# Third and fourth layer of a conditional residual network: from tiles sorted by expert to four batches side by side in 32-wide TensorE tiles

## The chip, the cores and the metric

One core of one Trainium2 chip runs the kernel. The metric is the device time of one execution in microseconds (us), lower is better. Everything is fp32.

## What is computed

The input is `x` of 32 batches x 32 tokens x 128 features, and `cond` of 32 x 8, one weight per batch and expert. Four layers are added to their own input, one after another. Cut to what matters:

```python
x = x + (x @ W_base.T + b_base + 2 * sum_e cond[b,e] * (x @ As[e].T) @ Bs[e].T)      # layer 1
x = x + sum over the top 2 experts of w[b,e] * mlp_e(x)  +  mlp_shared(x)             # layer 2, gelu(x@gate) * (x@up) @ down, inner width 512
w_bot = sum_g cond[b,g] * (weight[g] * mask)                                          # layer 3: one 128x128 matrix for each batch
x = x + x @ w_bot[b].T + bias
e = argmax(cond[b])                                                                   # layer 4: one expert for each batch
x = x + (silu(x @ W_up[e].T + b_up[e]) * (x @ W_gate[e].T + b_gate[e])) @ W_down[e].T + b_down[e]   # inner width 256
```

## The kernel before, in words

Activations lie transposed: features on the 128 partitions, the 1024 tokens along the columns (`x1`, `x2`, `x3`, `x4`). The program is written by hand, one instruction stream for each engine, with semaphores between them; the order of the streams is the order of the work.

**Start (layer 1, routing).** TensorE forms layer 1 (L779 to L792). VectorE finds the two best experts of each batch and builds tables: which batch goes to which slot of which tile, and each tile's expert (L513 to L603). Every table has two parts, one for the second layer (22 tiles of four batches, 88 slots, `S1`) and one for the fourth (14 tiles, 56 slots, `S3`). The ranks and counts come from two small matmuls (L786, L787), the slot offsets from another (L822), and the weights of the slots from L649, L650 and the matmul L863. Beside this, TensorE runs the shared MLP (L801, L804, L811), ScalarE its gelu (L370) and VectorE its product (L554).

**Second layer.** 22 tiles of four batches (128 columns), two in flight (`u` = 0, 1). GpSimd gathers the four batches (L311), VectorE and ScalarE copy the expert's weights into a fixed place (L615, L378), TensorE multiplies gate, up and down with 4 x 128x128 matmuls each (L832, L838, L847), ScalarE applies gelu (L391), VectorE forms the product (L622) and adds the result to the batches' places in `x2` (L637). TensorE's stream is `step(i)`: gate and up of one tile, down of the other.

**Third layer.** It has two ways. For the first 6 batches ScalarE scales the 8 masked matrices by the batch's weights (L358) and GpSimd sums them (L298, L301), early, beside the shared MLP; then one matmul for each batch (L887). For the other 26 batches VectorE scales the columns of `x2` by each expert's weights (L689) and TensorE accumulates 8 matmuls over them, in three parts of 10, 12 and 4 batches (L897). VectorE adds bias and residual (L697).

**Fourth layer.** 14 tiles of four batches of one expert each. Batches are gathered by GpSimd, ScalarE and VectorE (L334, L437, L747), TensorE multiplies (L913 for up and gate, L922 for down), ScalarE applies silu (L446), VectorE the product (L724) and the sum (L733), and ScalarE copies each batch's columns to its place in `x4` (L454). The weights of the 14 tiles are loaded on SyncE's queue during the second layer (L276). One DMA writes the whole result at the end (L282).

Two pieces say most of what the change replaces, TensorE's loop of the third layer and its order in the fourth:

```python
            for q in range(1, NQ):
                width = (PARTS[q + 1] - PARTS[q]) * S
                for g in range(E):
                    n = (q - 1) * E + g
                    pe.wait_ge(xs_ready, n + 1)
                    mm(x3_banks[q][:, 0:width], mw[:, g, :], xs[n % NXS][:, 0:width], start=(g == 0), stop=(g == E - 1)
...
            for t in range(1, N3):
                up_gate3(t)
                down3(t - 1)
```

Of the kernel before, what the change touches and what calls it, by code (L numbers as in the profile page):

```python
# [18 lines left out]
P = 128  # L19
# [6 lines left out]
N3 = (B + E * (GB - 1)) // GB  # L26
S1, S3 = N1 * GB, N3 * GB
# [4 lines left out]
BU3, BG3, BD3 = range(3 * I3, 3 * I3 + 2 * C3 + 1, C3)  # L32
W3 = BD3 + 1
ROW1 = 2 * GB + 4
LEVELS = E.bit_length() - 2
NK = B // GB


PARTS = (0, 6, 16, 28, B)
NQ, QB = len(PARTS) - 1, PARTS[1]  # L40
QT = S * max(hi - lo for lo, hi in zip(PARTS, PARTS[1:]))
NXS = 6
LATE = 2 * C1 - 1

# [17 lines left out]
SM, NSM = columns([("cond_er", B), ("cond_bc", E * B), ("b_base", 1), ("b_mix", 1)])  # L62
# [24 lines left out]
def build(nc, lead_d, cst_d, small_d, shared_d, l2w_d, expert_d, l3w_d, out_d):  # L87
# [7 lines left out]
    with ctx:  # L95
# [16 lines left out]
        l2w = sb("l2w_sb", [P, (E + 1) * P])  # L112
        exw = sb("expert_sb", [P, E, W1])
        l3w = sb("l3w_sb", [P, N3, W3])
# [10 lines left out]
        x3 = sb("x3", [P, NB * S])  # L125
        x4 = sb("x4", [P, NB * S])
# [5 lines left out]
        xg3 = sb("xg3", [P, N3, TT])  # L132
        ysum = [sb(f"ysum{u}", [P, TT]) for u in range(3)]
        mw = sb("mw", [P, E, P])
        terms = [sb(f"terms{n}", [P, E, P]) for n in range(2)]
        wsum = sb("wsum", [P, QB, P])
        xs = [sb(f"xs{n}", [P, QT]) for n in range(NXS)]
        zeros = sb("zeros", [P, HT // 2])

# [6 lines left out]
        sel = sb("sel", [B, 2, E])  # L146
# [12 lines left out]
        cnt = sb("cnt", [B, 2 * E])  # L159
        ctmp = sb("ctmp", [B, 2 * E, NK])  # L160
        nt = sb("nt", [B, 2, E])
        cumt = sb("cumt", [B, 2, E, E])
        cum = sb("cum", [B, 2, E])
        st = sb("st", [B, 2, E])
        st4 = sb("st4", [B, 2, E])
        pos = sb("pos", [B, 2, E])
        eq = sb("eq", [B, S1 + S3, E])
        mt = sb("mt", [B, S1 + S3])
        mb = sb("mb", [B, S1 + S3])
        offf = sb("offf", [1, S1 + S3])  # L170
        le = sb("le", [1, N1 + N3, E])
        ef = sb("ef", [1, N1 + N3])
        ec = sb("ec", [1, N1 + N3])
        tab_off = sb("tab_off", [1, S1 + S3], i32)
        tab_e = sb("tab_e", [1, N1 + N3], i32)
# [13 lines left out]
        x3_banks = pm + py  # L189
        RANK, COUNT, SLOT = 0, 2 * E, 4 * E  # L190
# [4 lines left out]
        in_sh, in_l2, in_l3 = sem("in_sh"), sem("in_l2"), sem("in_l3")  # L195
# [10 lines left out]
        x2_ready, mw_ready = sem("x2_ready"), sem("mw_ready")  # L206
# [5 lines left out]
        terms_ready, wsum_step, wsum_ready = sem("terms_ready"), sem("wsum_step"), sem("wsum_ready")  # L212
        xs_ready, xs_used, x3_done, x3_ready = sem("xs_ready"), sem("xs_used"), sem("x3_done"), sem("x3_ready")

        up3_done, gate3_done = pair("up3_done"), pair("gate3_done")
        silu_done, h3_ready = [pair(f"silu_done{c}") for c in range(C3)], [pair(f"h3_ready{c}") for c in range(C3)]

        xg3_first, xg3_second, xg3_ready = sem("xg3_first"), sem("xg3_second"), sem("xg3_ready")
        y3_done, y3_ready, y3_spread = pair("y3_done"), pair("y3_ready"), pair("y3_spread")
        y3_added = sem("y3_added")  # L220
# [3 lines left out]
        LAST1, LAST3 = N1 // 2 - 1, N3 // 2 - 1  # L224
# [31 lines left out]
        @block.sync  # L256
        def _(sp):

            sp.dma_start(lead[:, 0:HT + P], lead_d[:, 0:HT + P]).then_inc(in_x[0], 16)
            sp.dma_start(cst[:], cst_d).then_inc(in_cst, 16)  # L260
            sp.dma_start(lead[:, HT + P:], lead_d[:, HT + P:]).then_inc(in_x[1], 16)
            sp.dma_start(small[:], small_d).then_inc(in_small, 16)
            sp.dma_start(l2w[:], l2w_d).then_inc(in_l2, 16)
            sp.dma_start(shw[:], shared_d).then_inc(in_sh, 16)
            for e in range(E):
                sp.dma_start(exw[:, e, :], expert_d[e]).then_inc(in_ex[e], 16)

            for e in range(E):
                sp.wait_ge(in_ex[e], 16)
                sp.sem_inc(ex_there, 1)  # L270

            regs = registers(sp, "expert3", 1)
            sp.wait_ge(tabs_ready, TABLES)
            with sp.Fori(0, N3) as t:
                e = load(sp, regs, tab_e[0:1, ds(t + N1, 1)], EXPERT)[0]
                sp.dma_start(l3w[:, ds(t, 1), :].rearrange("p o n -> p (o n)"),  # L276
                             l3w_d[ds(e, 1)].rearrange("o p n -> p (o n)")).then_inc(in_l3, 16)

            for u in range(2):
                sp.wait_ge(y3_spread[u], GB * LAST3)  # L280
            sp.wait_ge(y3_added, 2 * GB)
            sp.dma_start(out_d, x4[:, 0:T]).then_inc(out_sent, 16)  # L282
            sp.wait_ge(out_sent, 16)

        @block.gpsimd
        def _(pool):
# [3 lines left out]
            nc.gpsimd.memset(x3[:, T:], 0.0).then_inc(pads_set, 1)  # L290


            def sum_terms(b):
                pool.wait_ge(terms_ready, (b + 1) * E)
                rest, step = E // 2, b * LEVELS
                while rest > 1:
                    some = terms[b % 2][:, 0:rest, :]
                    nc.gpsimd.tensor_tensor(some, some, terms[b % 2][:, rest:2 * rest, :], ALU.add).then_inc(wsum_step, 1)  # L298
                    rest, step = rest // 2, step + 1
                    pool.wait_ge(wsum_step, step)  # L300
                nc.gpsimd.tensor_tensor(wsum[:, b, :], terms[b % 2][:, 0, :], terms[b % 2][:, 1, :], ALU.add  # L301
                                        ).then_inc(wsum_ready, 1)
# [11 lines left out]
            for b in range(QB - 2):  # L314
                sum_terms(b)
            pool.wait_ge(tabs_ready, TABLES)
            pool.wait_ge(pads_set, 3)
            pool.wait_ge(x1_ready, 2)
            gather(0, load(pool, regs, slots(0), TOKEN))
            for b in range(QB - 2, QB):  # L320
                sum_terms(b)
            gather(1, load(pool, regs, slots(1), TOKEN))

            pool.load(regs, slots(2))
            for i in range(2, LAST1):
# [5 lines left out]
            def gather3(i, offs):  # L331
                for u in range(2):
                    for j in range(GB):
                        nc.gpsimd.tensor_copy(xg3[:, ds(i * 2 + u, 1), j * S:(j + 1) * S].rearrange("p o n -> p (o n)"),  # L334
                                              x3[:, ds(offs[u * GB + j], S)]).then_inc(xg3_ready, 1)

            pool.load(regs, slots(N1 // 2 + 1))
            pool.wait_ge(x3_ready, NQ)
            for i in range(1, LAST3):
                gather3(i, values(pool, regs, TOKEN))  # L340
                pool.load(regs, slots(i + (N1 // 2 + 1)))
            gather3(LAST3, values(pool, regs, TOKEN))

        @block.scalar
        def _(act):
# [7 lines left out]
            def scale_terms(lo, hi):  # L353
                for n in range(lo, hi):
                    b, g = n // E, n % E
                    if b >= 2 and g == 0:
                        act.wait_ge(wsum_ready, b - 1)
                    nc.scalar.activation(terms[b % 2][:, g, :], mw[:, g, :], ACT.Copy,  # L358
                                         scale=sm("cond_bc")[:, g * B + b:g * B + b + 1]).then_inc(terms_ready, 1)


            act.wait_ge(in_small, 16)
            act.wait_ge(mw_ready, 2)
            scale_terms(0, E)
            some = -(-(QB - 1) * E // LATE)
            for n in range(LATE):
# [4 lines left out]
                scale_terms(E + n * some, min(E + (n + 1) * some, QB * E))  # L371


            regs = registers(act, "table", 4 * GB)
# [57 lines left out]
            offs = load(act, regs[0:2 * GB], slots(N1 // 2), TOKEN)  # L432
            act.wait_ge(x3_ready, NQ)
            act.wait_ge(pads_set, 3)
            for u in range(2):
                for j in range(GB // 2, GB):
                    nc.scalar.copy(xg3[:, u, j * S:(j + 1) * S], x3[:, ds(offs[u * GB + j], S)]  # L437
                                   ).then_inc(xg3_second, 1)


            def silu(u, i):
                act.wait_ge(up3_done[u], i + 1)
                for c in range(C3):
                    past(act, h3_ready[c][u], i)
# [5 lines left out]
            def spread(u, i, offs, sums):  # L450

                act.wait_ge(y3_ready[u], i + 1)
                for j in range(GB):
                    nc.scalar.copy(x4[:, ds(offs[j], S)], sums[:, j * S:(j + 1) * S]).then_inc(y3_spread[u], 1)  # L454
# [524 lines left out]
```

## Time and profile before

| what | value |
|---|---|
| median of 3 runs | 136.19 us (135.71 to 136.32) |
| the profiled execution: its own time | 135.55 us |
| the profiled execution: span from first to last instruction | 133.2 us |
| TensorE busy | 123.9 us, 93% of the span |
| VectorE, ScalarE, GpSimd busy | 93.5, 77.8, 40.3 us |
| mean granted TensorE clock | 0.996 of full speed |
| DMA | 14.86 MB, mean 112 GB/s |

The profile's span is 2.35 us shorter than the same execution's device time. In the rows PE is the matmul side of TensorE and PEld its weight loads, DVE is VectorE, ACT ScalarE, POOL GpSimd, SP SyncE; a "q" behind a name is that engine's sequencer or DMA queue. A matmul of fp32 stands in the trace as two matmul instructions with a weight load each, so "x8" is four matmuls of the program.

### The profile page before, as it was taken

How to read it: one execution, taken by the hardware profiler on the slowest of the kernel's cores; microseconds unless marked ns; L12 is line 12 of the kernel's file. 1: busy time of each engine (PE TensorE's matmuls, PEld its weight loads, DVE VectorE, ACT ScalarE, POOL GpSimd, SP SyncE). 2: the span in 40 equal slices, each digit the busy share in tenths (PEclk: the TensorE clock that was granted, in tenths of full speed). 3: DMA queues.
4: the chain of work that ended last, by engine and by line, in shares of the span. 5: the costliest groups of instructions: out<-in, count | busy, mean ns of one | idle time of the engine just before them, and what ended most of it. 6: DMA issues, size and time to landing. Idle time of an engine off the chain costs nothing.

```text
span 133.2 us, 3288 instructions
## 1 busy us (share of the span) xinstructions
PE 123.9 (93%) x830; PEld 101.0 (76%) x830; DVE 93.5 (70%) x277; ACT 77.8 (58%) x208; POOL 40.3 (30%) x161
## 2 busy tenths in 40 slices
PE   6999989999699999999999999999999979999950
PEld 5343424336599999999999999998676669999940
DVE  1685999979967676767575766675799657485860
ACT  3519988785637666676666676751600025696760
POOL 4003799359903211321132113200000037740000
PEclk9999999999999999999999999999999999999998
DMA  4999999038999810000000000000000000000003
GB/s 133 318 398 424 428 422 419 39 95 270 283 336 340 315 39 2 0 0 5 2 0 0 2 7 0 0 0 5 2 0 0 0 0 7 0 2 0 0 2 160
DMA packets 4098, 14.86 MB, mean 112 GB/s; under 512 B 464, under 2 KB 624, under 8 KB 4080
## 3 DMA queue, kind: packets, MB, share of 16 engines
q1 hardware_dynamic: 4080, 14.66, 29.7%
q8 instruction: 6, 0.10, 0.3%
q14 instruction: 12, 0.10, 0.2%
HBM read 14.13 MB, written 0.52 MB: 110 GB/s over the span
## 4 chain that ended last, share of the span: by engine, by line
PE 82%; DVE 10%; issue 2%; DVEq 1%; ACT 1%; ACTq 0%
PE py L847 15%; PE pg L832 13%; PE pu L838 13%; PE py L897 5%; PE pg L913 5%; PE pu L913 4%; PE py L922 4%; PE pm L897 3%; PE pg L801 3%; PE pu L804 3%; PE py L811 2%; PE pu L775 2%; PE pg L779 2%; DVE wt L615 2%; DVE hb L554 2%
## 5 line engine op out<-in xcount | busy, mean ns | idle before, releaser
L378 ACT COPY wt<-expert_sb 128x512 f32 x44 | 26.9, 618 | 16.5 <-PE pu L838 9.0
L311 POOL COPY xg<-x 128x32 f32 x88 | 14.5, 211 | 41.5 <-PE pu L838 37.7
L847 PE MATMUL py<-hb,wt 128*128 128x128 f32 x176 | 23.4, 276 | 0.5 <-DVE hb L622 0.5
L832 PE MATMUL pg<-xg,wt 128*128 128x128 f32 x176 | 23.3, 275 | 0.2 <-DVE wt L615 0.2
L838 PE MATMUL pu<-xg,wt 128*128 128x128 f32 x176 | 23.3, 275 | 0.0
L622 DVE TENSOR_TENSOR hb<-pu,gl 128x512 f32<-128x512 f32 x22 | 15.1, 691 | 10.2 <-PE pu L838 9.8
L832 PEld LDWEIGHTS pg<-xg,wt 128*128 128x128 f32 x176 | 21.4, 192 | 1.0 <-issue 1.0
L847 PEld LDWEIGHTS py<-hb,wt 128*128 128x128 f32 x176 | 21.4, 192 | 0.7 <-DVE hb L622 0.6
L637 DVE SCALAR_TENSOR_TENSOR x<-py,wslot,x 128x32 f32 x88 | 16.1, 243 | 8.1 <-PE py L847 8.0
L838 PEld LDWEIGHTS pu<-xg,wt 128*128 128x128 f32 x176 | 21.4, 192 | 0.0
L358 ACT ACTIVATE terms<-mw,small_sb 128x128 f32<-128x128 f32 x48 | 14.9, 390 | 3.8 <-DVE mw L541 3.2
L298 POOL TENSOR_TENSOR terms<-terms 128x512 f32<-128x512 f32 (+1 forms) x12 | 12.5, 1041 | 11.1 <-ACT terms L358 10.6
L391 ACT ACTIVATE gl<-pg 128x512 f32<-128x512 f32 x22 | 13.1, 597 | 4.3 <-PE pg L832 3.9
L334 POOL COPY xg<-x 128x32 f32 x48 | 7.7, 212 | 24.7 <-DVE x L697 22.5
L615 DVE COPY wt<-expert_sb 128x512 f32 x22 | 11.6, 531 | 0.4 <-issue 0.4
L724 DVE SCALAR_TENSOR_TENSOR hb<-pu,l3w_sb,gl 128x128 f32<-128x128 f32 x28 | 8.5, 346 | 4.1 <-PE pu L913 2.3
L446 ACT ACTIVATE gl<-pg,l3w_sb 128x128 f32<-128x128 f32 x28 | 8.7, 363 | 4.0 <-PE pg L913 3.8
L689 DVE TENSOR_TENSOR xs<-x,small_sb 128x320 f32<-128x320 f32 (+2 forms) x24 | 9.2, 440 | 1.2 <-PE py L897 1.1
L913 PE MATMUL pg<-xg,l3w_sb 128*128 128x128 f32 x56 | 8.6, 276 | 1.0 <-DVE xg L747 1.0
L922 PE MATMUL py<-hb,l3w_sb 128*128 128x128 f32 x56 | 8.8, 279 | 0.2 <-DVE hb L724 0.2
L913 PE MATMUL pu<-xg,l3w_sb 128*128 128x128 f32 x56 | 8.5, 275 | 0.0
L454 ACT COPY x<-ysum 128x32 f32 x48 | 6.8, 218 | 2.6 <-issue 2.5
(111 smaller groups left out, 145.9 us busy)
## 6 DMA issues: line engine op xcount, KB each, us to landing
expert_sb<-expert_dram SPq DMA_DIRECT2D x8, 768.0 KB, 12.3
l3w_sb<-l3w_dram SPq DMA_DIRECT2D x14, 386.5 KB, 4.2
shared_sb<-shared_dram SPq DMA_DIRECT2D x1, 768.0 KB, 6.9
l2w_sb<-l2w_dram SPq DMA_DIRECT2D x1, 576.0 KB, 5.5
out_dram<-x SPq DMA_DIRECT2D x1, 512.0 KB, 2.7
lead_sb<-lead_dram SPq DMA_DIRECT2D x1, 384.0 KB, 3.9
lead_sb<-lead_dram SPq DMA_DIRECT2D x1, 320.0 KB, 2.9
small_sb<-small_dram SPq DMA_DIRECT2D x1, 145.0 KB, 4.4
```

What stands on the lines that cost most here:

```text
L311: nc.gpsimd.tensor_copy(xg[u][:, j * S:(j + 1) * S], x1[:, ds(offs[u * GB + j], S)]).then_inc(xg_ready[u], 1)
L358: nc.scalar.activation(terms[b % 2][:, g, :], mw[:, g, :], ACT.Copy, scale=sm("cond_bc")[:, g * B + b:g * B + b + 1]).then_inc(terms_ready, 1)
L378: return nc.scalar.copy(wt[u][:, lo:lo + I1], exw[:, ds(e, 1), lo:lo + I1].rearrange("p o n -> p (o n)"))
L391: nc.scalar.activation(gl[u][:], pg[u][:], ACT.Gelu_apprx_tanh).then_inc(gelu_done[u], 1)
L615: V.tensor_copy(wt[u][:, 0:I1], exw[:, ds(e, 1), 0:I1].rearrange("p o n -> p (o n)")).then_inc(wg_ready[u], 1)
L622: V.tensor_tensor(hb[u][:], pu[u][:], gl[u][:], ALU.mult).then_inc(h_ready[u], 1)
L637: V.scalar_tensor_tensor(x2[:, ds(offs[j], S)], py[u][:, j * S:(j + 1) * S], wslot[:, s:s + 1], x2[:, ds(offs[j], S)], ALU.mult, ALU.add). ...
L832: last = mm(pg[u][:, c * TT:(c + 1) * TT], wt[u][:, c * P:(c + 1) * P], xg[u][:], start=True, stop=True)
L838: last = mm(pu[u][:, c * TT:(c + 1) * TT], wt[u][:, I1 + c * P:I1 + (c + 1) * P], xg[u][:], start=True, stop=True)
L847: last = mm(py[u][:, 0:TT], wt[u][:, 2 * I1 + c * P:2 * I1 + (c + 1) * P], hb[u][:, c * TT:(c + 1) * TT], start=(c == 0), stop=(c == C1 - 1))
L913: last = mm(result[:, c * TT:(c + 1) * TT], l3w[:, t, lo + c * P:lo + (c + 1) * P], xg3[:, t, :], start=True, stop=True)
L922: last = mm(py[u][:, 0:TT], l3w[:, t, 2 * I3 + c * P:2 * I3 + (c + 1) * P], hb[u][:, c * TT:(c + 1) * TT], start=(c == 0), stop=(c == C3 - 1))
```

## The change

The third and fourth layer no longer sort batches into tiles. Batches go in their own order, four at a time (a group, `q` = 0 to 7), token-major: each batch has 32 token rows, and the four batches of a group lie on partitions 0-31, 32-63, 64-95 and 96-127 of one PSUM bank. Each batch is its own matmul whose stationary operand is 32 columns wide, so it uses a 32-column strip of the array.

* The 32 mixed matrices are formed by TensorE during the second layer: `mix(n)`, n = 0 to 3, after the iterations 1 to 4, each 8 matmuls with 32 rows, 32 columns and 512 moving columns. VectorE adds an identity (the residual) while it takes them out of PSUM; 8 DMAs write them to DRAM, 4 read them back transposed.
* A group then takes: `project2` (4 matmuls of 128 columns), a bias added by VectorE, a 128x128 transpose, a copy by ScalarE, `up_gate3` (4 matmuls of 512 columns), biases by VectorE, silu by ScalarE, the product by GpSimd, two transposes, a copy by ScalarE, `down3` (8 matmuls of 128 columns), the sum by VectorE and an output DMA of 64 KB for the group.
* The fourth layer's weights are loaded for each of the 32 batches (384 KB each) in four parts of 8: the first early, the second after the mixing, the third and fourth into the place of the second layer's expert weights once these were last used. 32 bias loads of 80 KB are new.
* The tables' second part (56 slots, 14 tiles) is gone, and L649 and L650 move from after the last gate weight copy to between the shared products 2, 3 and 4. VectorE's masking (L541), ScalarE's L358 and GpSimd's L298 and L301 are gone; GpSimd masks with two products of 128x512.
* SyncE raises `ex_there` (the sign that the second layer's expert weights have come) behind the first 8 of the new weight loads.

The diff, cut to its core:

```diff
+            def write_planes(pair_of_r):
+                sp.wait_ge(plane_ready, 4 * (pair_of_r + 1))
...
+            sp.wait_ge(tab3_ready, 1)
+            e = experts3(0)
+            load_weights(0, e)
+            for n in range(E):
                 sp.wait_ge(in_ex[n], 16)
                 sp.sem_inc(ex_there, 1)
...
+            load_biases(0, e)
+            write_planes(0)
+            e = experts3(1)
+            load_biases(1, e)
+            read_planes(0)
+            write_planes(1)
+            e = experts3(2)
+            load_biases(2, e)
+            read_planes(1)
+            sp.wait_ge(mix_done, 2 * GB)
+            e = experts3(1)
+            load_weights(1, e)
...
+            for q in range(NG):
+                sp.wait_ge(x4_ready, q + 1)
+                sp.dma_start(out_d[q * P:(q + 1) * P, :], b3[:, q, 2 * I3:]).then_inc(out_sent, 16)
...
+            pool.wait_ge(in_l2, 16 * 2)
+            for c in range(2):
+                cols = slice(c * 512, (c + 1) * 512)
+                nc.gpsimd.tensor_tensor(lm[:, cols], lm[:, cols], mask[:, cols], ALU.mult).then_inc(masked, 1)
...
+            def add_bias_y(q):
+                pool.wait_ge(x3n_ready, q + 1)
+                nc.gpsimd.tensor_tensor(b3[:, q, 2 * I3:], x3n[q % 2][:], b3[:, q, 2 * I3:], ALU.add).then_inc(x3b_ready, 1)
+            def mult3(q):
+                pool.wait_ge(silu_ready, q + 1)
+                pool.wait_ge(ug_ready, q + 1)
+                past(pool, ht_done, max(q - 1, 0))
+                nc.gpsimd.tensor_tensor(h3[q % 2], sl[q % 2], ug[q % 2][:, I3:], ALU.mult).then_inc(h3_ready, 1)
...
+            turn(0)
+            for q in range(NG):
+                if q + 1 < NG:
+                    turn(q + 1)
+                if q:
+                    turn_hidden(q - 1)
+                silu(q)
+            turn_hidden(NG - 1)
...
+                if MIX <= i < MIX + GB:
+                    n = i - MIX
+                    dve.wait_ge(in_wide, 16)
+                    dve.wait_ge(mix_done, 2 * n + 2)
+                    for rr in range(2):
+                        r, half = n // 2 * 2 + rr, n % 2
+                        V.scalar_tensor_tensor(planes[:, r * QW + half * 512:r * QW + (half + 1) * 512], diag,
+                                               diag_at[:, 2 * r + half:2 * r + half + 1], pm[rr][:],
+                                               ALU.is_equal, ALU.add).then_inc(plane_ready, 1)
...
+            for q in range(NG):
+                add_bias3(q)
+                if q + 2 < NG:
+                    keep_x3(q + 2)
+                if q >= 2:
+                    finish3(q - 2)
...
+            def mix(n):
...
+                for j in range(GB):
+                    for rr in range(2):
+                        r, half = n // 2 * 2 + rr, n % 2
+                        rows = slice(r * S, (r + 1) * S)
+                        last = mm(pm[rr][j * B:(j + 1) * B, :], sm("cond_mix")[rows, j * B:(j + 1) * B],
+                                  lm[rows, half * 512:(half + 1) * 512], start=True, stop=True)
...
+                down(1, i)
+                if MIX <= i < MIX + GB:
+                    mix(i - MIX)
...
+            def project2(q):
...
+                for j in range(GB):
+                    b = q * GB + j
+                    last = mm(pm[q % 2][j * S:(j + 1) * S, 0:P], x2[:, b * S:(b + 1) * S], wmix[:, b, :],
+                              start=True, stop=True)
...
+            def up_gate3(q):
...
+                for j in range(GB):
+                    b = q * GB + j
+                    last = mm(pg[q % 2][j * S:(j + 1) * S, :], x3t[:, b * S:(b + 1) * S], w3(b, 0, 2 * I3),
+                              start=True, stop=True)
...
+            def down3(q):
...
+                for c in range(C3):
+                    for j in range(GB):
+                        b = q * GB + j
+                        last = mm(py[q % 2][j * S:(j + 1) * S, 0:P], ht[q % 2][:, c * P + j * S:c * P + (j + 1) * S],
+                                  w3(b, 2 * I3 + c * P, P), start=(c == 0), stop=(c == C3 - 1))
...
+            for q in range(NG):
+                up_gate3(q)
+                if q + 1 < NG:
+                    if q == 0:
+                        pe.wait_ge(x2_ready, 3)
+                    turn(q + 1)
+                if q + 2 < NG:
+                    project2(q + 2)
+                if q >= 2:
+                    down3(q - 2)
+                if q >= 1:
+                    turn_hidden(q - 1)
+            down3(NG - 2)
+            turn_hidden(NG - 1)
+            down3(NG - 1)
```

## Rows read from the trace of the kernel before

**Rows 1.** The page: span, and busy time of each engine.

```profile
span 133.2 us, 3288 instructions
PE 123.9 (93%) x830; PEld 101.0 (76%) x830; DVE 93.5 (70%) x277; ACT 77.8 (58%) x208; POOL 40.3 (30%) x161
```

**Rows 2.** Stages: start:end, length, busy us (instructions) by engine, clock, DMA.

```profile
core 0: us, PE busy (x) PEld busy (x) DVE busy (x) ACT busy (x) POOL busy (x), PEclk, DMA share, GB/s
10.72:36.88 26.16, 23.77 (x79) 11.57 (x79) 22.96 (x46) 21.21 (x60) 18.98 (x34) 1.00 0.77 294
36.88:92.74 55.86, 55.86 (x497) 55.72 (x498) 37.69 (x125) 35.46 (x58) 11.96 (x72) 1.00 0.18 62
92.74:108.92 16.18, 15.19 (x68) 10.20 (x66) 13.32 (x38) 2.58 (x7) 0.26 (x2) 1.00 0.00 1
108.92:126.94 18.02, 18.02 (x158) 17.80 (x159) 11.65 (x39) 12.19 (x63) 7.44 (x47) 1.00 0.01 2
```

**Rows 3.** Chain of waits, second layer's start: start us, length us, what.

```profile
23.77 0.33 PE pm L822 x2
24.11 1.06 PE pg L801 x2
25.16 0.86 PE pu L804 x2
...
33.68 1.34 DVE wpick L649
...
35.13 0.89 DVEq L653
...
36.13 0.70 DVE hb L622
...
36.88 1.16 PE py L847 x8
38.04 0.89 PE pg L832 x8
```

**Rows 4.** Chain of waits, third layer.

```profile
90.75 2.00 PE py L847 x16
92.74 0.86 PE pg L875 x2
93.60 0.86 PE pu L876 x2
...
100.97 6.96 PE py L897 x32
```

**Rows 5.** Timeline: start us, us, engine, instruction; waits in brackets.

```profile
8.52 0.23 PE L786 MATMUL pm<-sel,cst_sb 32*32 32x16 f32 x2
...
8.60 0.21 PE L787 MATMUL pm<-sel,ones 32*32 32x16 f32 x2
...
12.05 2.08 POOL L298 TENSOR_TENSOR terms<-terms 128x512 f32<-128x512 f32 x2 [9.88 <-ACT terms L358]
...
12.86 0.69 DVE L554 TENSOR_TENSOR hb<-pu,gl 128x512 f32<-128x512 f32 x1 [1.35 <-PE pu L804]
...
29.72 1.64 ACT L378 COPY wt<-expert_sb 128x512 f32 x3
...
33.89 1.06 PE L838 MATMUL pu<-xg,wt 128*128 128x128 f32 x8
...
94.26 1.28 ACT L429 ACT_TABLE_LOAD   x1
```

**Rows 6.** Groups of instructions by shape: busy us, mean ns | idle before.

```profile
L391 ACT ACTIVATE gl<-pg 128x512 f32<-128x512 f32 x22 | 13.1, 597 | 4.3 <-PE pg L832 3.9
L378 ACT COPY wt<-expert_sb 128x512 f32 x44 | 26.9, 618 | 16.5 <-PE pu L838 9.0 <-PE py L847 6.2
L446 ACT ACTIVATE gl<-pg,l3w_sb 128x128 f32<-128x128 f32 x28 | 8.7, 363 | 4.0 <-PE pg L913 3.8
L454 ACT COPY x<-ysum 128x32 f32 x48 | 6.8, 218 | 2.6 <-issue 2.5
L298 POOL TENSOR_TENSOR terms<-terms 128x512 f32<-128x512 f32 x6 | 8.0, 1333 | 10.6 <-ACT terms L358 10.6
L298 POOL TENSOR_TENSOR terms<-terms 128x256 f32<-128x256 f32 x6 | 4.5, 749 | 0.5
L554 DVE TENSOR_TENSOR hb<-pu,gl 128x512 f32<-128x512 f32 x7 | 4.8, 686 | 2.2 <-PE pu L804 2.1
L733 DVE SCALAR_TENSOR_TENSOR ysum<-py,l3w_sb,xg 128x128 f32<-128x128 f32 x12 | 4.2, 348 | 2.8 <-ACT x L454 2.3
```

**Rows 7.** DMA: a timeline row of the queue, then issues by size and landing time.

```profile
27.91 13.64 SPq L276 DMA_DIRECT2D l3w_sb<-l3w_dram  x12
...
cst_sb<-cst_dram SPq DMA_DIRECT2D x1, 54.8 KB, 2.8
```

More of the change, by code:

```diff
@@ L31 @@
 W1 = 3 * I1
-BU3, BG3, BD3 = range(3 * I3, 3 * I3 + 2 * C3 + 1, C3)
-W3 = BD3 + 1
+W3 = 3 * I3
+WB3 = 2 * I3 + P
 ROW1 = 2 * GB + 4
-LEVELS = E.bit_length() - 2
 NK = B // GB
[L39 to L42, printed above, removed]
+NG = B // GB
+TS = S // GB
+QW = TS * D
 LATE = 2 * C1 - 1
+MIX = 1
 WARM = 3
@@ L273, in _ @@
[L273 to L282, printed above, removed]
@@ L283, in _, with experts3 @@
-            sp.wait_ge(out_sent, 16)
+            sp.dma_start(lm, l2w_d).then_inc(in_l2, 16)
+            sp.dma_start(mask, mask_d).then_inc(in_l2, 16)
+            for e in range(2, E):
+                sp.dma_start(exw[:, e, :], expert_d[e]).then_inc(in_ex[e], 16)
+            sp.dma_start(wide[:], wide_d).then_inc(in_wide, 16)
+            regs = registers(sp, "expert3", B // 4)
+            def experts3(part):
+                return load(sp, regs, tab_3[0:1, part * (B // 4):(part + 1) * (B // 4)], EXPERT[0:1] * (B // 4))
@@ new lines, in load_biases, with load_weights @@
+            def load_biases(part, e):
+                for n in range(B // 4):
+                    b = part * (B // 4) + n
+                    sp.dma_start(b3[b % GB * S:(b % GB + 1) * S, b // GB, :],
+                                 l3b_d[ds(e[n], 1)].rearrange("o p n -> p (o n)")).then_inc(in_b3, 16)
+            def load_weights(part, e):
+                for n in range(B // 4):
+                    b = part * (B // 4) + n
+                    sp.dma_start(w3(b, 0, W3), l3w_d[ds(e[n], 1)].rearrange("o p n -> p (o n)")
+                                 ).then_inc(in_w3[b // GB], 16)
@@ new lines, in _ @@
+            e = experts3(1)
+            load_weights(1, e)
+            e = experts3(3)
+            load_biases(3, e)
+            for part in range(2, 4):
+                e = experts3(part)
+                if part == 3:
+                    for u in range(2):
+                        sp.wait_ge(wg_ready[u], N1 // 2)
+                        sp.wait_ge(wu_ready[u], N1 // 2)
+                        sp.wait_ge(wd_ready[u], N1 // 2)
+                else:
+                    for u in range(2):
+                        tiles = (LAST_USE[GB - 1] - u) // 2 + 1
+                        sp.wait_ge(wg_ready[u], tiles)
+                        sp.wait_ge(wu_ready[u], tiles)
+                        sp.wait_ge(wd_ready[u], tiles)
+                load_weights(part, e)
@@ L429, in _ @@
             nc.scalar.activation(idle[:, 1:2], ones[:, 0:1], ACT.Silu)
[L432 to L444, printed above, removed]
-                    cols = slice(c * TT, (c + 1) * TT)
-                    nc.scalar.activation(gl[u][:, cols], pg[u][:, cols], ACT.Silu,
-                                         bias=l3w[:, ds(i * 2 + u, 1), BU3 + c:BU3 + c + 1].rearrange("p o n -> p (o n)")
-                                         ).then_inc(silu_done[c][u], 1)
@@ L450, in spread @@
[L450 to L454, printed above, removed]
-            def late_slots(i, tiles):
-                n = tiles * GB
-                return load(act, regs[0:n], tab_off[0:1, ds(i * (2 * GB) + (S1 - 3 * GB), n)], TOKEN[0:1] * n)
-            def step3(i, offs):
-                act.wait_ge(y3_spread[0], (i - 1) * GB)
-                spread(1, i - 2, offs, ysum[1])
-                silu(1, i)
-                act.wait_ge(y3_spread[1], (i - 1) * GB)
-                spread(0, i - 1, offs[GB:], ysum[0])
@@ L485, in _, with turn, silu @@
[L485 to L490 removed]
+            def turn(q):
+                act.wait_ge(x3t_done, q + 1)
+                nc.scalar.copy(x3t[:, q * P:(q + 1) * P], pm[q % 2][:, P:2 * P]).then_inc(x3t_ready, 1)
+            def silu(q):
+                act.wait_ge(ug_ready, q + 1)
+                past(act, h3_ready, max(q - 1, 0))
+                nc.scalar.activation(sl[q % 2], ug[q % 2][:, 0:I3], ACT.Silu).then_inc(silu_ready, 1)
@@ L883, in _ @@
+            pe.wait_ge(in_wide, 16)
+            pe.wait_ge(in_mix, 16 * GB)
+            pe.wait_ge(plane_ready, 2 * GB)
             for u in range(2):
                 pe.wait_ge(y_added[u], GB * (N1 // 2))
-            for b in range(QB):
-                cols = slice(b * S, (b + 1) * S)
-                last = mm(x3_banks[0][:, cols], wsum[:, b, :], x2[:, cols], start=True, stop=True)
-            last.then_inc(x3_done, 1)
+            project2(0)
+            project2(1)
+            turn(0)
@@ L917, in down3 @@
-            def down3(t):
-                u, i = t % 2, t // 2
-                past(pe, y3_ready[u], i)
-                for c in range(C3):
-                    pe.wait_ge(h3_ready[c][u], i + 1)
-                    last = mm(py[u][:, 0:TT], l3w[:, t, 2 * I3 + c * P:2 * I3 + (c + 1) * P],
-                              hb[u][:, c * TT:(c + 1) * TT], start=(c == 0), stop=(c == C3 - 1))
-                last.then_inc(y3_done[u], 1)
-            pe.wait_ge(in_l3, 16 * N3)
-            up_gate3(0)
@@ L928, in _ @@
-            for t in range(1, N3):
-                up_gate3(t)
-                down3(t - 1)
-            down3(N3 - 1)
+            pe.wait_ge(sh_gelu, LATE + 1)
+            for q in range(NG):
+                up_gate3(q)
[3 more added lines that the diff above has]
+                    turn(q + 1)
+                if q + 2 < NG:
+                    project2(q + 2)
+                if q >= 2:
+                    down3(q - 2)
+                if q >= 1:
+                    turn_hidden(q - 1)
```

459 lines of the change are left out of this document (184 added, 275 removed).

## The prediction

> **What bounds the kernel now.** I read the page's engine shares first, then the stages, then the chain of waits. TensorE is busy 93% of the span [rows 1]. By stages [rows 2]: in the second layer (36.88 to 92.74) TensorE has no idle time at all, while VectorE works 67% and ScalarE 63% of it; the third layer with the last shared part takes 16.18 us, the fourth layer's steady part 18.02 us, again with TensorE full. In the start (10.72 to 36.88) TensorE idles 2.4 us. So whatever is put on TensorE during the second layer costs its full time, and what is taken off it after 92.74 is a gain. The stretch that the change rewrites, from 92.74 to the end at 133.2, is 40.5 us.
>
> **Prices on TensorE.** A program matmul of fp32 is two passes. A matmul of 512 columns takes 0.86 us in a full stream [rows 3], so 0.43 a pass; four of 128 columns take 0.89 [rows 3], so 0.11 a pass. These times are those of the moving columns: narrowing the stationary operand to 32 columns does not shorten them. The new code therefore pays only if passes on different strips of the array run side by side, and no row of this trace has two strips in use. The bounds from rows for `up_gate3` (8 passes of 512 columns) are 0.86 us (four strips truly together) and 3.43 us (one after another).
>
> **The change, part by part.**
>
> *Start.* The waits that end last before the second layer runs freely are L649 (1.34 us, then L650's 0.89, shown as queue time) and the product at 36.13 [rows 3]. Both move to where VectorE has slack, and the halves for the fourth layer's tables go too. TensorE then gets from its last up matmul before them (33.89 + 1.06 [rows 5]) over the small slot matmul (0.33, as L822) to the first down at about 35.3 instead of 36.88: -1.6 us. Less VectorE work upstream gives some of TensorE's remaining idle time: I take -2.2 in all, bounds 0 and -3.5. SyncE now raises `ex_there` behind 8 issues of 384 KB; by the 1.14 us a piece of the old loads [rows 7] that ends near 23 us, and the first copy of expert weights is at 29.72 [rows 5]: hidden, unless the first table came 6 us later.
>
> *Mixing.* Four times 8 matmuls of 512 columns, in the stage where TensorE has no gap. All eight strips together: 0.86 us each time. One after another: 6.9. To this comes the change of tile shape: the small matmul L822 takes 0.33 for what 2 x 144 columns make 0.25, and the large one behind it 1.06 instead of 0.86 [rows 3], so 0.28 for going there and back. Together 4 x 1.14 = +4.6 us; bounds 4.6 and 28.6. VectorE's two takeouts (0.69 each by L554 [rows 6]) stand behind the wait for the mixing, and behind them its next product; that product waits for a gate and up pair of 1.8 us anyway, so nothing is late. The reading and writing of 4 MB through DRAM lies in a stage whose DMA share is 0.18 [rows 2], some 30 us before it is needed.
>
> *Third and fourth layer.* From 92.74: shared gate and up 1.72 [rows 4], two `project2`, a transpose, shared down 0.86, a shape change. Small passes: two 32x32 matmuls start 0.08 us apart with two passes each [rows 5], 0.04 a pass, a floor of issue. `project2` (8 passes) is then 0.32, `down3` (16 passes) 0.64; bounds 0.22 and 0.89, 0.45 and 1.79. A fp32 transpose isn't in the trace: one or two passes of 128 columns, 0.11 or 0.22, and I take 0.22 since every fp32 matmul of the trace has two. So the lead-in is 1.72 + 0.64 + 0.22 + 0.86 + 0.28 = 3.7; beside it ScalarE's gelu and the table load that ends at 95.5 [rows 5] leave the first transposed group ready in time. The loop: 8 x 0.86 (up and gate) + 7 x 0.22 + 6 x 0.32 + 8 x 0.64 + 8 x 0.45 (two transposes each) + 15 shape changes x 0.28 = 6.9 + 1.5 + 1.9 + 5.1 + 3.6 + 4.2 = 23.2 us, 2.9 a group. The tail: 1.5 waiting for the last product, 0.5 for ScalarE's copy, 0.35 for the sum (L733 [rows 6]), 2.8 for the last DMA of 64 KB (the 54.8 KB load took 2.8 [rows 7]) = 5.2. Sum 32.1 against 40.5: -8.4.
>
> *Does another engine hold a group over 2.9 us?* In ScalarE's order silu(q) stands behind the copy of the hidden(q-1). The loop is: copy of 256 columns (about 0.42, between L454's 0.22 for 32 columns and L378's 0.62 for 512), silu of 256 0.44 (between L446's 0.36 for 128 and L391's 0.60 for 512), GpSimd's product 0.75 (L298 at 256 columns [rows 6]), transposes 0.45, four handovers of about 0.1: 2.45 us. It is close, but below. VectorE needs 0.69 + 0.35 + 0.35, GpSimd 0.75 + 0.69. GpSimd's products did not stretch VectorE's operations that read PSUM: L554 at 12.86 takes its usual 0.69 with L298 beside it [rows 5, 6].
>
> *Weights.* 384 KB a batch at 1.14 us [rows 7]: a part of 8 takes 9 us. The last part is released when the last weights have been copied, before the last down matmuls begin 2 us ahead of the third layer [rows 4], so it lands 8 us after that layer's start; group 6 asks for it 3.7 + 6 x 2.9 = 21 us after. Hidden by 13 us.
>
> **Sum.** 133.2 - 2.2 + 4.6 - 8.4 = 127.2 us of span, with the 2.35 us around it 129.6 for this execution, whose own time of 135.55 is 0.64 under the median. I forecast 130.0.
>
> **What the whole forecast hangs on.** The trace shows both passes of a matmul in one place of the array, the second starting 0.43 us after the first and never sooner [rows 3]. The Trainium skill, TensorEngine Tiling (Array Packing), section Tiling Modes, says that different tiles run weight loads and matmuls in parallel. No row of before shows it; by that rule the sum is the 130.0 above. The same skill speaks against the change too (below).
>
> **Rivals.**
>
> *Slower: the second pass blocks the queue.* The two passes of one matmul need the same strip, so the second waits 0.43 us; if matmuls also start strictly in program order, all behind it wait too. Then a matmul overlaps only the last pass of the one before, and n matmuls cost n + 1 passes. `up_gate3` costs 5 x 0.43 = 2.13, a mixing 9 x 0.43 = 3.87, `project2` 0.56, `down3` 1.0. Mixing becomes 4 x (3.87 + 0.28) = 16.6; the loop 17.0 + 1.5 + 3.4 + 8.0 + 3.6 + 4.2 = 37.7, lead-in and tail 9.4: 47.1, +6.6. Sum 133.2 - 2.2 + 16.6 + 6.6 = 154.2, so 156.5 us as run. It decides early: the sum above leaves 6.2 us of gain over 64 matmuls of 512 columns, so the change loses once one of them costs more than about 0.26 us on average (0.16 in my sum, 0.51 here). For it: two passes in the same place are back to back in every row. Against it: the trace has no case where a pass on another strip was waiting. The Trainium skill, TensorE: Matmul & The Clock Gate, Part 3, states that matmuls are in program order in start and end; by that rule this rival is the outcome.
>
> *Much slower: strips don't overlap at all.* Mixing 28.6; loop 27.4 + 1.5 + 5.3 + 14.3 + 3.6 + 4.2 = 56.3; about 185 us.
>
> *No gain: the group is bound by handovers.* If the loop of copy, silu, GpSimd product and transposes takes 3.6 us instead of 2.45 (GpSimd at 1.33 us a product, L298's price at 512 columns [rows 6], and the rest in slower handovers), 8 groups take 29 us: 133.2 - 2.2 + 4.6 - 2.6 + 2.35 = 135.4.
>
> *Better.* One pass for a transpose and perfect overlap of small matmuls take 2.6 + 2.1 us off: 125.
>
> **How the numbers follow.** Side by side as summed or better: 0.48, at 125 to 134 us. The queue blocked by second passes, wholly or partly: 0.38, at 140 to 158. No overlap: 0.05. Handovers: 0.09, at 134 to 138. A measurement of this kernel can tell about 0.5% from no change. Faster 0.48, same 0.05, slower 0.47. Cases of both signs hold the chance, so the range must reach from 125 to 158; the likeliest case alone has 125 to 134.
>
> **What would show it.** Right: in the trace after, the four `up_gate3` matmuls of a group begin within a few hundredths of each other and last 0.9 us together, a mixing takes 1.1 us, the second layer grows by about 5 us, and a group takes 2.9 us. Wrong: starts 0.43 us apart in these, a group of 4.9 us and a second layer longer by 17 us (the blocked queue); 0.86 apart (no overlap); or TensorE idle before the transposes of the hidden with GpSimd as the releaser (handovers). A drop of the granted clock below 1.00 in the new loop would add to any of them, and I have no term for it.

## The result and the profile after

The changed kernel takes 123.56 us (median of 10 runs, 123.41 to 124.48) against 135.78 us of the kernel before on the same chips: ratio 0.909, 95% interval 0.907 to 0.912. Ratios here and below leave out runs more than 1.5% slower than the fastest of their kernel, medians hold all runs. The forecast was 130.0 us with a range from 125 to 158. The kernel got faster by the means that was forecast, strips working side by side, but the size was wrong: the gain is 12.2 us instead of 6, and the time lies 1.4 us under the range. What was priced wrong are the small passes and the transposes of the third and fourth layer.

The page and the stages of the changed kernel (the stages are cut where the same work begins: first down, third layer, first `up_gate3`, end of the last `up_gate3`):

```profile
span 122.3 us, 3308 instructions
PE 116.2 (95%) x948; PEld 82.1 (67%) x948; DVE 76.7 (63%) x222; ACT 56.6 (46%) x104; POOL 27.7 (23%) x112
```

```profile
34.23:94.88 60.65, 60.65 (x562) 56.68 (x562) 42.87 (x133) 35.73 (x59) 12.47 (x75) 1.00 0.67 177
94.88:99.16 4.28, 3.75 (x27) 1.29 (x30) 1.81 (x7) 2.27 (x4) 0.91 (x2) 1.00 1.03 413
99.16:115.81 16.65, 16.56 (x221) 6.81 (x224) 8.27 (x19) 6.41 (x20) 7.29 (x13) 1.00 0.66 256
115.81:122.30 6.49, 2.56 (x52) 1.28 (x43) 1.47 (x4) 1.06 (x3) 1.22 (x2) 0.93 0.12 36
```

Beside [rows 1, 2], TensorE is as full as before, but it now has less to do behind the second layer. Term by term, in us of span:

| term | forecast | measured | from |
|---|---|---|---|
| start: first down of the second layer | -2.2 | -2.65 | 36.88 [rows 3] to 34.23 |
| mixing: length of the second layer | +4.6 | +4.8 | 55.86 [rows 2] to 60.65 |
| third and fourth layer, to the end | -8.4 | -13.0 | 40.46 to 27.42 |
| span | 127.2 | 122.3 | |

The chain of waits of the changed kernel: one mixing (L819) in the second layer, one steady group, and the tail (start us, length us, what):

```profile
42.47 0.89 PE py L793 x8
43.36 1.02 PE pm L819 x16
44.38 1.09 PE pg L778 x8
...
107.74 1.00 PE pg L864 x8
108.73 0.26 PE pm L856
109.00 0.36 PE pm L850 x8
109.35 0.44 PE py L881 x16
109.79 0.37 PE pu L872 x2
110.16 0.99 PE pg L864 x8
...
114.77 1.04 PE pg L864 x8
...
115.83 0.47 DVE wt L687
116.31 1.26 issue
117.56 0.77 POOLq L91
...
118.38 0.45 PE pu L872 x2
...
119.28 0.69 PE py L881 x16
```

A mixing is 16 passes of 512 columns and takes 1.02, and the gate matmuls behind it 1.09 instead of 0.89. A group is 2.42 us from one `up_gate3` (L864) to the next: 8 passes of 512 columns in 1.00, one transpose (L856), 8 passes of `project2` (L850) in 0.36, 16 passes of `down3` (L881) in 0.44, two transposes (L872). The groups by shape and the timeline (the weight loads of one `up_gate3`) say how this can be:

```profile
L819 PE MATMUL pm<-arena,small_sb 32*32 32x512 f32 x64 | 4.3, 600 | 0.0
...
L856 PE MATMUL pm<-wide_sb,xg 128*128 128x128 f32 x8 | 2.6, 328 | 0.3 <-DVE xg L682 0.3
```

```profile
112.50 0.16 PEld L864 LDWEIGHTS pg<-expert_sb,hs 128*32 128x32 f32 x8 [0.17 <-issue]
```

One slice of 0.05 us of `up_gate3`, L864 alone (busy us and, in brackets, the passes under way on PE, then PEld):

```profile
107.95:108.00 0.05, 0.05 (x4) 0.00 (x0) 1.00 0.92 369
```

The 64 passes of L819 last 600 ns each, and the engine is busy with them for 4.3 us, not 38: they overlap. All eight weight loads of an `up_gate3` go within 0.16 us, those of the second passes too, and at least four passes are under way from its first slice to its last. And L856 stands as x8 for 8 transposes: a transpose is one instruction, where a matmul is two.

### The profile page after: what moved, and what is told of

Read it like the earlier page. It is cut to its first block, busy times and chain, and to the rows that moved or that the text cites. A ratio compares the mean times of both kernels' runs of the same rounds, so it can differ in the third digit from the quotient of the medians.

```text
span 122.3 us, 3308 instructions
## 1 busy us (share of the span) xinstructions
PE 116.2 (95%) x948; PEld 82.1 (67%) x948; DVE 76.7 (63%) x222; ACT 56.6 (46%) x104; POOL 27.7 (23%) x112
## 4 chain that ended last, share of the span: by engine, by line
PE 88%; DVE 7%; issue 2%; POOLq 1%; ACT 0%; DVEq 0%
PE pg L778 17%; PE py L793 16%; PE pu L784 16%; PE pg L864 7%; PE py L757 4%; PE pm L819 3%; PE pg L747 3%; PE pu L750 3%; PE py L881 2%; PE pu L721 2%; PE pg L725 2%; PE pu L872 2%; PE pm L850 2%; DVE hb L554 2%; DVE eq L572 2%
## 5 line engine op out<-in xcount | busy, mean ns | idle before, releaser
L374 POOL COPY xg<-x 128x32 f32 x88 | 14.6, 210 | 55.5 <-PE pu L784 46.4
L618 DVE TENSOR_TENSOR hb<-pu,gl 128x512 f32<-128x512 f32 x22 | 15.2, 692 | 10.7 <-PE pu L784 7.4
L439 ACT ACTIVATE gl<-pg 128x512 f32<-128x512 f32 x22 | 13.1, 597 | 10.3 <-PE pg L778 10.1
L419 ACT ACTIVATE gl<-pg 128x512 f32<-128x512 f32 x7 | 4.2, 597 | 17.2 <-PE pg L747 17.2
L687 DVE TENSOR_TENSOR wt<-pg,b 128x512 f32<-128x512 f32 x8 | 5.5, 691 | 7.6 <-PE pg L864 7.6
L757 PE MATMUL py<-hb,shared_sb 128*128 128x512 f32 x14 | 7.3, 603 | 0.2 <-DVE hb L554 0.2
L747 PE MATMUL pg<-x,shared_sb 128*128 128x512 f32 x14 | 7.3, 605 | 0.1
L397 POOL TENSOR_TENSOR wt<-wt 128x256 f32<-128x256 f32 x8 | 5.8, 727 | 5.9 <-ACT wt L488 5.9
L750 PE MATMUL pu<-x,shared_sb 128*128 128x512 f32 x14 | 7.1, 592 | 0.0
L391 POOL TENSOR_TENSOR b<-xg,b 128x128 f32<-128x128 f32 x8 | 3.6, 455 | 14.7 <-DVE xg L682 14.7
L554 DVE TENSOR_TENSOR hb<-pu,gl 128x512 f32<-128x512 f32 x7 | 4.8, 692 | 2.6 <-PE pu L750 2.2
L493 ACT COPY wt<-pu 128x256 f32<-128x256 f32 x8 | 3.0, 372 | 7.4 <-PE pu L872 7.4
```

The lines of the kernel that those rows point to most:

```text
L374: nc.gpsimd.tensor_copy(xg[u][:, j * S:(j + 1) * S], x1[:, ds(offs[u * GB + j], S)]).then_inc(xg_ready[u], 1)
L439: nc.scalar.activation(gl[u][:], pg[u][:], ACT.Gelu_apprx_tanh).then_inc(gelu_done[u], 1)
L618: V.tensor_tensor(hb[u][:], pu[u][:], gl[u][:], ALU.mult).then_inc(h_ready[u], 1)
L747: mm(pg[n % 2][:], shw[:, c * P:(c + 1) * P], x1[:, half], start=True, stop=True).then_inc(sh_g, 1)
L750: mm(pu[n % 2][:], shw[:, I1 + c * P:I1 + (c + 1) * P], x1[:, half], start=True, stop=True).then_inc(sh_u, 1)
L757: mm(py[h][:], shw[:, 2 * I1 + c * P:2 * I1 + (c + 1) * P], hb[n % 2][:], start=(c == 0), stop=(c == C1 - 1 or n == LATE - 1)).then_inc(sh ...
```

## The experiments

Each is the changed kernel with one edit; ratios are to the kernel before. The changed kernel itself, run again on one of these chips, had 124.27 us and 0.916 (0.910 to 0.921), so differences below about 0.7% between variants are not told apart by the times, and I go by their rows. Executions also differ ahead of the work that is compared: the first gate of the shared MLP starts at 10.85 us in the changed kernel's trace and at 11.10 in that of its repetition.

**Are the strips the gain?** `up_gate3` at full width:

```diff
-                    last = mm(pg[q % 2][j * S:(j + 1) * S, :], x3t[:, b * S:(b + 1) * S], w3(b, 0, 2 * I3),
+                    last = mm(pg[q % 2][:], x3t[:, q * P:(q + 1) * P], w3(b, 0, 2 * I3),
```

> up_gate3 multiplies all 128 columns of the group by each batch's weights into the whole bank, so each strip holds the last batch's product: the same number of passes, none of them in a strip of its own. Theory (the gain comes from passes on different strips running side by side): up_gate3 takes 3.4 us instead of 1.0, eight times, the kernel 19 us more, about 142. Rival (narrow stationary operands are cheap by themselves, or TensorE isn't what sets the group): under 5 us more.

One run of 142.91 us. Its chain:

```profile
99.46 3.43 PE pg L864 x8
102.90 0.11 PE pm L856
```

3.43 us instead of 1.00, eight times, is 19.4 us, as much as the whole difference in time (142.91 against 123.56). The second row is the price that I lacked: a transpose behind a full-width matmul takes 0.11, behind a strip 0.26 as above. So one pass is 0.11, and a change of width 0.15.

**Does a strip's waiting pass block the others?** The list of batches `j` in `up_gate3` becomes `(0, 1, 2, 3, 0, 1, 2, 3)`, then `(0, 0, 1, 1, 2, 2, 3, 3)`.

> up_gate3 is done twice, in the order of batches 0 1 2 3 0 1 2 3. Theory (strips run independently as long as neighbours in the program lie on different strips): 1.0 becomes 1.86 us, 8 x 0.86 = 6.9 us more, about 130.5. If a strip takes one matmul (two passes) ahead and no more, the same.

> up_gate3 is done twice, in the order 0 0 1 1 2 2 3 3. Theory A (each strip has a queue of its own, nothing blocks the others): as in turn, 1.86 us each, about 130.5. Rival B (a strip takes one pass running and one waiting, and a third pass at the head blocks all behind it, the rule of my slower rival with a depth of two): four passes in one strip let the next strip begin only when the third has started, 0.86 later, so up_gate3 takes 3 x 0.86 + 4 x 0.43 = 4.3 us, 26 us more, about 150.

131.03 and 130.16 us, one run each. An `up_gate3` in the chain of the first, in the chain of the second, and the second's weight loads in its timeline:

```profile
104.55 1.85 PE pg L864 x16
```

```profile
107.25 1.87 PE pg L864 x16
```

```profile
107.18 0.18 PEld L864 LDWEIGHTS pg<-arena,hs 128*32 128x32 f32 x8 [0.17 <-issue]
107.63 0.15 PEld L864 LDWEIGHTS pg<-arena,hs 128*32 128x32 f32 x4 [0.28 <-issue]
108.06 0.15 PEld L864 LDWEIGHTS pg<-arena,hs 128*32 128x32 f32 x4 [0.28 <-issue]
```

The order doesn't matter. Two loads go to each strip at once, then one to each strip every 0.43 us, though in the program the four passes of a strip stand one behind the other (that the first eight loads are two for each strip follows from the 1.87 us, the rows don't name the strip). Four passes of a strip take four times 0.43 us, so a narrow pass is no cheaper than a wide one. Written in this order, a pass that waits for its own strip holds nobody else back: the outcome of the slower rival did not come, neither for two passes a strip nor for four. Whether TensorE does this or the compiled order of the passes differs from the program's, these runs don't tell.

**The transposes.** All 24 as `mm(..., eye, start=True, stop=True)`:

> All 24 transposes of 128x128 (8 of x, 16 of the hidden) become plain matmuls with the identity. Theory (a transpose is one pass of 0.11 us where a matmul is two): 24 x 0.11 = 2.6 us more, about 126. Rival (the group is set by the handovers, not by TensorE): under 1 us more.

127.18 us, ratio 0.931 (0.923 to 0.938), span 125.5. A group's transposes:

```profile
110.10 0.42 PE pm L856 x2
...
111.31 0.64 PE pu L872 x4
```

0.42 and 0.64 against 0.26 and 0.37: 0.14 for each transpose, 3.2 us of span. That is somewhat more than the 0.11 of a second pass; why isn't shown. The prediction had put a second pass on every transpose.

**The product on GpSimd.** `mult3` goes to VectorE's stream, behind `finish3(q - 2)`:

```diff
+                V.tensor_tensor(h3[q % 2], sl[q % 2], ug[q % 2][:, I3:], ALU.mult).then_inc(h3_ready, 1)
-                nc.gpsimd.tensor_tensor(h3[q % 2], sl[q % 2], ug[q % 2][:, I3:], ALU.mult).then_inc(h3_ready, 1)
```

> Only the product of silu(up) and gate moves from GpSimd to VectorE. Theory A (in the steady part TensorE sets the pace at 2.42 us a group and the loop of copy, silu, product and transposes, 2.02 us, is hidden): the group stays at 2.42 us, and only the tail, where the loop is open, gets shorter, by 0.3 to 0.4 us for each of the last two products: 122.5 to 123.5 us. Rival B (GpSimd's product relieves VectorE, which would else be late with the biases): the group grows to 2.6 us or more, 124.5 us or more.

124.04 us, ratio 0.909 (0.902 to 0.916), as the changed kernel's. The group stays at 2.42 us (107.39 to 109.80 in its chain), and from the end of the last `up_gate3` to the end of the last `down3` it takes 3.6 us instead of 4.2. The span is 1.0 shorter (121.3); 0.6 of it lies behind the last `up_gate3`, the rest mostly ahead of the first down (33.88 against 34.23), where the edit changes nothing, and the times don't show a gain. In the steady part it doesn't matter who forms the product; GpSimd needs 0.73 us for it and VectorE 0.43, and only the open end of the loop pays the difference.

**Changes of width.** In TensorE's stream of a group `turn(q + 1)` moves from behind `up_gate3` to ahead of `turn_hidden(q - 1)`:

> TensorE's order of a group becomes up_gate3, project2, down3, turn, turn_hidden: the two kinds of transposes stand together, so that a group has two changes between 32-column and full-width matmuls instead of four. Theory (each change costs 0.15 us, as a transpose takes 0.11 behind a full-width matmul and 0.26 behind a strip): 0.29 less a group, 2.13 us instead of 2.42, about 2.0 us less in all. Rival (then the loop of copy, silu, product and transposes, 2.02 us, or ScalarE's copy of the transposed x ahead of the next up_gate3 takes over): under 1 us less.

123.94 us, 0.911 (0.906 to 0.916), not apart from the 124.27 of the changed kernel on the same chip. A group in its chain:

```profile
107.57 0.18 issue
107.75 1.06 PE pg L864 x8
108.82 0.22 PE pm L850 x8
109.03 0.44 PE py L881 x16
109.47 0.26 PE pm L856
109.73 0.22 PE pu L872 x2
```

The rival that named ScalarE's copy had it: all but `up_gate3` fell from 1.43 to 1.14, as two changes of 0.15 should, and `up_gate3` with the wait before it rose from 1.00 to 1.24, since ScalarE's copy of the transposed x ends only at 107.66. The group is 2.38. With the product on VectorE as well:

> Transposes together and the product on VectorE. Theory: the loop of handovers gets 0.3 us shorter, so nothing holds the group over 2.13 us, and the tail is 0.5 us shorter: 2.5 us less than the changed kernel. Rival (VectorE, with four operations a group, is late): no better than the transposes together alone.

123.94 us, 0.912 (0.906 to 0.917): no better, as the copy still holds the group. So the transpose was moved a group ahead (`turn(q + 2)`, in ScalarE's order too, and VectorE's `keep_x3(q + 2)` ahead of `add_bias3(q)`):

> The transpose of x is done one group earlier (group q + 2 instead of q + 1), beside the transposes of the hidden, and VectorE takes the projected x out ahead of the biases; so ScalarE's copy of it has a whole group to finish. Theory (two changes of matmul shape a group less are worth 0.29 us, which the transposes together gave back through up_gate3's wait for that copy, 1.24 us instead of 1.00): the group falls to about 2.14 us, the kernel 1.7 to 2.0 us under the changed kernel, ratio about 0.90. Rival (the loop of copy, silu, product and transposes, or VectorE's new order, holds the group): 2.3 us or more, under 1 us.

```profile
105.31 0.99 PE pg L865 x8
...
107.49 0.99 PE pg L865 x8
...
113.43 0.44 PE pu L873 x2
113.86 1.04 PE pg L865 x8
...
117.48 0.45 PE pu L873 x2
```

The group falls to 2.18 us, so two width changes a group did cost nearly their price (0.24 of 0.29). But the kernel has 123.22 us, 0.908 (0.904 to 0.911): 0.3 us under the changed kernel and not apart from it, where 1.7 to 2.0 were expected. From the start of the first `up_gate3` to the end its trace is 0.7 us shorter (22.4 against 23.1). Only the four groups between the first two and the last two are bound by TensorE. In the first, the transpose a group ahead waits for VectorE; in the last, the hidden's transposes stand 4.05 us apart for two groups, 2.02 each, which is the loop of copy, silu, product and transposes. With the product on VectorE:

> The same with the product on VectorE. Theory: if GpSimd's longer product holds the group in the kernel before this one, the group gets to 2.14 us here, and the tail is 0.5 us shorter: 2.2 to 2.5 us under the changed kernel. Rival (VectorE is late with the biases): slower than with GpSimd.

123.04 us, 0.907 (0.904 to 0.911), span 120.9. This is the shortest median here, but not apart from the changed kernel's 0.909.

**The start.** L577 and L579 go back to behind the last `copy_gate`:

> L577 and L579 (the slots' weights) go back to behind the last gate weight copy, where they stood before. Theory (their place was worth about 1.6 us of the 2.65 by which the second layer starts sooner): first down later by 1.0 to 1.8 us, 124.6 to 125.4. Rival (the shorter tables gave the gain, the place nothing): within 0.4 us.

123.82 us, 0.907 (0.900 to 0.914), first down at 33.78. Here their place is worth nothing, against the step of the prediction. What was different before is in the rows of VectorE's copies of gate weights. Before, with GpSimd's third-layer sums beside them:

```profile
29.43 2.13 POOL L298 TENSOR_TENSOR terms<-terms 128x512 f32<-128x512 f32 x2
...
29.58 2.28 DVE L615 COPY wt<-expert_sb 128x512 f32 x2
```

Here two such copies take 0.75 us. So, on top of the late place:

```diff
+            for n in range(7):
+                nc.gpsimd.tensor_tensor(scrap[n][:], x1[:, 0:HT // 2], x1[:, HT:HT + HT // 2], ALU.add)
```

> The kernel with L577 and L579 in their old, late place, and GpSimd doing seven sums of 128x256 of two SBUF operands, their results unused, between the first and the second gather, where it did the third layer's sums before. Theory (the second layer started late before because VectorE's copies and products of two SBUF operands waited for GpSimd's sums: 1.14 to 1.21 us a copy of gate weights then, 0.43 now): the copies go back to over 1 us, the first down comes 1.5 to 2.5 us later than the 33.8 us of the kernel with the late place alone. Rival (the shorter tables gave it): within 0.3 us of that kernel.

125.23 us, 0.919 (0.912 to 0.926). VectorE in the kernel with the late place alone, then with the sums:

```profile
28.28 0.75 DVE L609 COPY wt<-expert_sb 128x512 f32 x2
...
31.06 0.87 DVE L643 TENSOR_TENSOR wpick<-eq,wd 32x704 f32<-32x704 f32 x1
```

```profile
29.24 1.41 DVE L612 COPY wt<-expert_sb 128x512 f32 x2
...
32.12 1.40 DVE L646 TENSOR_TENSOR wpick<-eq,wd 32x704 f32<-32x704 f32 x1
```

The first shared gate and the first down in the two chains, again with the late place alone, then with the sums:

```profile
10.60 1.10 PE pg L747 x2
...
33.78 1.16 PE py L793 x8
```

```profile
11.55 1.10 PE pg L750 x2
...
35.38 1.16 PE py L796 x8
```

The first down moves from 33.78 to 35.38, 1.6 us later, as the theory had it. But 0.95 of this is there at the first shared gate, 16 us ahead of the first sum, and so is not the sums' doing. Counted from that gate, the first down comes after 23.18 us with the late place, 23.83 with the sums, 23.38 in the changed kernel and 26.08 in the kernel before. So the sums cost 0.65 us. Beside them two copies take 1.41 us instead of 0.75, far from the 1.1 us each of before, and `wpick` 1.40 instead of 0.87, in part beside GpSimd's gathers, while L644, which reads PSUM, keeps its 0.69. That the sums would cost nothing with the early place is likely but not shown, as no run has the two together. Of the 2.7 us that the start became shorter, another 0.7 is there when VectorE begins its last shared product (18.17 us after the gate before, 17.50 after). The rest, about 1.4 us, wasn't separated: shorter tables, and the longer sums of before, are both open.

**The loads.** The third part of the weights waits for all expert weights' last use:

> The third part of the fourth layer's weights waits for the last use of all expert weights, as the fourth does, instead of the last use of experts 0 to 3. In the trace after, the 16 loads of both parts begin at 87.8 us and the queue is full until about 107; group 6 starts at 112.5. Theory (5 us of cover are left): loads begin near 93 and end near 112, 0 to 1.5 us more. Rival (the prediction's cover of 13 us): no difference. Rival (loads have no cover): 4 us or more.

124.16 us, 0.908 (0.899 to 0.917), span 122.6: no difference. The 16 late loads begin at 92.74 instead of 87.82, but the DMA engines were full in both, and their share falls under 0.5 at 111 us instead of 109. So the loads ended 2 us later, and the run shows a cover of at least 2 us, not of 5. Then `MIX = 5`:

> The four mixings stand behind iterations 5 to 8 instead of 1 to 4. TensorE does the same work. Theory (SyncE's queue works in order, so the planes' trip through DRAM and the 24 late weight loads, 9.2 MB at about 410 GB/s, all slide 26 us and then reach past the end of the second layer): loads end near 119 to 123, 6 to 12 us more. Rival (transfers are hidden anyway): within 0.5 us.

141.82 us, 1.035 (1.025 to 1.046): 18 us, more than both. The chain, and what GpSimd waits for:

```profile
106.83 10.27 DMA b<-l3b_dram
...
120.02 1.87 PE pg L864 x8
```

```profile
POOL b L391 <- DMA b<-l3b_dram: 28.6, 1, 28.6
```

Not the last weights came late, but the last 8 bias loads of 80 KB. They are issued behind 8 weight loads of 384 KB, and land 10 us after; GpSimd and VectorE wait for all 32 biases before they add the first group's. TensorE's clock adds to it. The stretch behind 95 us:

```profile
95.00:141.00 46.00, 27.35 (x288) 10.69 (x286) 11.65 (x30) 9.82 (x27) 9.37 (x16) 0.81 0.82 265
```

TensorE is busy for 27.35 of 46.00 us, and the granted clock is 0.81 of full speed on average. From 112 to 117 us TensorE has no work at all; right behind that, from 117 to 121 us, its clock is 0.50, the lower of its two levels (1.2 GHz), and the `up_gate3` at 120.02 takes 1.87 us instead of 1.00.

## Why the prediction was right in kind and wrong in size

* **Bound now, and that mixing costs its full time:** right. +4.8 us against +4.6; a mixing takes 1.02 + 0.20. The mixed matrices go out in 16 DMAs, not the 8 of the change's description; TensorE never waits for them.
* **Strips side by side (0.48):** right, shown by the full-width run (3.43 us instead of 1.00). The Trainium skill, TensorEngine Tiling (Array Packing), section Tiling Modes, says that different tiles work in parallel; the trace agrees with four passes under way at a time and eight in 1.00 us. The Trainium skill, TensorE: Matmul & The Clock Gate, Part 3, says that matmuls start and end in program order. By it, with the passes of a strip one behind the other, an `up_gate3` would take 2.13 us, as the slower rival has it, and the doubled one with four passes a strip 13 x 0.43 = 5.6; the traces have 1.00 and 1.87. The measurement decides what such a kernel costs. Whether the passes left that order, or the compiled order is another, stays open.
* **The term that was mis-sized: transposes and small passes in the third and fourth layer.** "I take 0.22 since every fp32 matmul of the trace has two": a transpose is one pass, 0.11, so 23 of them were 2.5 us too dear. "0.04 a pass, a floor of issue" came from two 32x32 matmuls one behind the other: on four strips `down3` takes 0.44 us for 16 passes, 0.03 each, the time of its columns. This made 8 of them 1.6 us too dear and the six `project2` (0.22 instead of 0.32) 0.6. Together 4.7 us, and the stretch behind the second layer came out 4.6 us shorter than forecast. For the transposes both bounds were named and the dear one taken; the small passes were put 0.2 and 0.1 us above the cheap end of theirs.
* **Width changes, 0.28 there and back:** right: 0.15 + 0.14, and 0.58 a group against 0.56.
* **Lead-in and tail:** 4.28 us instead of 3.7, as shared down waited for VectorE's product; the last DMA 2.0 us instead of 2.8. They cancel.
* **Why even the case where both were cheap, 125 us, was above the result:** the range ended at that case, with nothing under it. The start gave 0.45 us more than forecast; the profiled run (124.06) lies 1.8 us over its span, where the prediction added 2.35, and 0.5 over the median. And the kernel before was lifted by 0.4 us from its profiled run to the forecast (129.6 to 130.0; with the 0.64 that the prediction names it would be 130.2).
* **Start:** the size was near (-2.65 against -2.2), the reason wrong. The prediction put 1.6 us on the place of L649 and L650; with GpSimd's sums gone it is worth nothing. Of the gain, 0.65 us is shown to be GpSimd's sums, and 1.4 us is open.
* **GpSimd and handovers:** the loop was put at 2.45 us under a group of 2.9; it is 2.02 under 2.42 (the hidden's transposes in the tail stand 2.02 us apart). Right that it hides in the steady part; it sets the last groups.
* **Weights:** hidden, as said. The cover is less than the 13 us forecast: the prediction counted a last part of 8 loads in 9 us, but 16 loads stand behind the release, from 87.8 to about 109 us, and group 6 begins at 112.57. That leaves 3.6 us.

## What to carry to other kernels

Matmuls with at most 32 output rows are worth a strip each, and with fp32 the two passes need no interleaving by hand; price them by their columns once for four strips, and add 0.15 us for each change between strip and full width. When a stage moves off an engine, look at what that engine's work did to its neighbours' rows, as with GpSimd's sums and VectorE's copies. In a short software pipeline of 8 groups, half of the groups can be start and end, as in the run with the transpose a group ahead: there the loop of handovers counts, not the busiest engine. And before a shift of a microsecond in the trace is given to an edit, see whether it is there already ahead of the edit's work.

## What the runs showed of the hardware

* Four strips, or eight 32x32 tiles of two row groups, run side by side in fp32: 8 passes of 512 columns in 0.86 + 0.14 us, 16 in 1.02, where 8 at full width take 3.43.
* Up to four passes for one strip standing in a row in the program do not delay the other strips: 1.87 us against 1.85.
* An fp32 transpose of 128x128 is one pass, 0.11 us behind a full-width matmul; as a matmul with the identity it costs 0.14 more in the group.
* A change from strips to full width costs 0.15 us, the other way 0.14 (`project2` 0.36 behind a transpose, 0.22 behind `up_gate3`).
* Beside GpSimd's sums of two SBUF operands, two 128x512 copies on VectorE take 1.41 us instead of 0.75; a sum that reads PSUM keeps its 0.69.
